# A four-layer pipeline kernel on one core: new instruction orders, PSUM banks and loop cut

## The chip, the cores and the metric

The kernel runs on one core of a Trainium2 chip. The metric is device time in microseconds (us) of one launch; the median of three runs before the change is 1585.02 us (1582.53 to 1585.47). Smaller is better.

## The reference

64 sequences of 128 tokens with 256 channels pass through four residual blocks, each behind a layer norm. `h` is the block input after the norm:

```python
x = x + out(groupnorm(retention(xpos(h@Wq), xpos(ctx@Wk), ctx@Wv)) * silu(h@g + b))  # stage a: 16 heads, decay mask
x = x + sigmoid(hr@Wr) * (relu(hk@Wk)**2 @ Wv)          # stage b: hr, hk mix each token with the one before
x = x + out(softmax(q k^T / 4) v)                       # stage c: 16 heads, queries from h, keys and values from ctx
x = x + (silu(h@Wg) * (h@Wu)) @ Wd                      # stage d: hidden size 768
```

Everything is float32. The kernel keeps that precision by splitting operands into a high part (fp32r) and the remainder (low part), and adds three matrix products: high by high, high weight-low, and low by high.

## The kernel before

The 64 sequences are handled as 32 groups of two (`GS = 2`), so each tile is 128 partitions by 512 elements. The work is a software pipeline over three groups. Body `k` handles group `u = k` in stage a, `j = k-1` in stages b and c, `i = k-2` in stage d, and the first steps of `n = k+1` (its layer norm, and the transposes `x_T` and `ctx_T`). Bodies -1, 0 and 1 fill the pipeline and are unrolled, bodies 2 to 30 are a hardware loop of 29 passes (`Fori(LOOP, REST)`), bodies 31, 32 and 33 drain it.

Every engine has its own `body(k)`: a list of steps written out by hand in the order in which the engine runs them. TensorE (PE), ScalarE (ACT), VectorE (DVE), GpSimd (POOL) and SyncE (SP, which issues the DMAs) each run their list in order and meet only at semaphores. Nothing reorders at run time: an instruction that waits holds all that stands behind it on its engine.

PE writes to the eight PSUM banks. `BANK_ITEMS` lists for each bank the results that use it in turn, with the lag of each: an item may be written when the one before it in the list has been read (`drained`). The table thus decides which reads a matmul waits for.

The steps that matter below, by name:

- On PE: `a_q`, `a_k`, `a_v`, `a_gate`, `a_out`, `b_key`, `b_recept`, `b_mix`, `c_q`, `c_k`, `c_v`, `c_out` are products of 8 matmuls (`token_major`, `channel_major`), each with a `_lo` half of 4. `d_hidden(i, h)` are 8 matmuls with a `_lo` of 4 for each of six slices h of the hidden layer, `d_down` 4 and 2. `*_T` are four 128x128 transposes each. `a_scores` and `c_scores` multiply 32-row pieces (24 matmuls for one sequence, and 8 more in `c_less_max`), `c_rough` makes rough scores for the softmax maximum, `a_attend` and `c_attend` write 32 columns at a time (32 matmuls).
- On ACT: `c_exp` (line 1147), four for each sequence, `osb` (1067: copies an attention result out of its bank), `d_th` and `d_h_hi` (1155, 1162), `x_hi` and `qv_high` (high parts; 1022, 1034).
- On DVE: `low` (low parts, 1337), `a_decay` (1404, four for each sequence), `c_max` (1475), `a_qv_low` (1378), `a_k_low` (1387), `b_mixed` (1458), `b_x2` (1465), `stats` (1326, 1330), `a_gate` (1355), `a_yg` (1425), `d_h` (1507, 1509).
- On POOL: the layer norms (`norm`), `a_gn` (the Newton steps of the group norm), `d_h_lo` and other low parts.

`CD.p` holds the four exponentials of one sequence; those of sequence 1 may be written only when `c_attend` of sequence 0 has read them, which `c_exp(j, 1, 0)` waits for.

Of the kernel before, what the change touches and what calls it, by code (L numbers as in the profile page):

```python
# [59 lines left out]
        ["ctx_T", -1]],  # L60
    "bank4": [["k", 0], ["x3_T", 2], ["a_score7", 0], ["rough1", 1], ["max_T", 1], ["a_y_T", 0], ["c_score4", 1],
        ["x1_T", 0], ["c_o1", 1]],
    "bank5": [["key", 1], ["gate", 0], ["hidden0", 2], ["c_k", 0], ["c_score1", 1], ["a_out", 0], ["x_T", -1]],
    "bank6": [["c_out", 2], ["k_T", 0], ["a_score6", 0], ["rough0", 1], ["rough7", 1], ["d_acc", 2]],
    "bank7": [["q", 0], ["recept", 1], ["a_score0", 0], ["a_score4", 0], ["rough2", 1], ["hidden3", 2], ["c_score7", 1]],
# [78 lines left out]
def build(nc, io):  # L144
    ctx = ExitStack()
    with ctx:
# [166 lines left out]
        def _(sp):  # L313
# [26 lines left out]
            def body(k):  # L340

                n = group(k + 1)
                i = group(k - 2)
# [41 lines left out]
            mask(1)  # L385
# [10 lines left out]
        def _(pe):  # L396
# [470 lines left out]
            def body(k):  # L867
# [5 lines left out]
                if u is not None:  # L873
                    a_q(u)
                if i is not None:
                    c_o_T(i, 1)
                if u is not None:
                    a_q_lo(u)
                if j is not None:
                    b_key(j)  # L880
                if i is not None:
                    c_y_T(i)
                if j is not None:
                    b_key_lo(j)
                if u is not None:
                    a_k(u)
                    a_k_lo(u)
                if i is not None:
                    c_out(i)
                    c_out_lo(i)  # L890
                if u is not None:
                    a_q_T(u)
                if j is not None:
                    b_recept(j)
                    b_recept_lo(j)
                    b_mix(j)
                    b_mix_lo(j)
                if u is not None:
                    a_gate(u)
                    a_k_T(u)  # L900
                    a_v(u)
                    a_v_lo(u)
                if i is not None:
                    x3_T(i)
                if u is not None:
                    a_gate_lo(u)
                    a_scores(u, 0)
                if i is not None:
# [55 lines left out]
                if i is not None:  # L964
                    d_hidden_lo(i, 5)
                if j is not None:
                    c_attend(j, 0)
                    c_scores(j, 1)
                    c_less_max(j, 1)
                if i is not None:  # L970
                    d_down(i, 3)
                    d_down_lo(i, 3)
                if n is not None:
                    x_T(n)
                if i is not None:
                    d_down(i, 4)
                if j is not None:
                    c_o_T(j, 0)
                if i is not None:
                    d_down_lo(i, 4)  # L980
                if n is not None:
                    ctx_T(n)
                if i is not None:
                    d_down(i, 5)
                if u is not None:
                    x1_T(u)
                if i is not None:
                    d_down_lo(i, 5)
# [951 lines left out]
```

## Time and profile before

| what | value |
|---|---|
| median of three runs | 1585.02 us |
| the profiled execution | 1586.83 us |
| its span, first to last instruction | 1584.9 us |
| busy PE, DVE, ACT, POOL over the span | 96%, 81%, 60%, 60% |
| mean granted clock of PE | 0.978 of full speed |
| DMA | 33.20 MB, mean 21 GB/s |

The profile gives each engine's busy time and, in rows of one instruction or several alike, start, duration and what it had waited for. A matmul's end is modelled, so PE is best read from start to start. The times of before come in three parts: filling up to 107.4 us, the loop of 29 passes up to 1463.9 us, and draining up to 1584.9 us.

### The profile page before, as it was taken

The numbers are of one execution on the slowest core, as the hardware profiler recorded it, in microseconds if no ns is written. First come the engines' busy times: TensorE is split into PE (matmuls) and PEld (weight loads), VectorE is DVE, ScalarE is ACT, GpSimd is POOL, SyncE is SP. The second block draws the span as 40 slices with busy tenths as digits, with TensorE's granted clock in tenths as the row PEclk, the third lists the DMA queues.
The fourth block names the chain that finished last, engine by engine and source line by source line (L and its number), as shares of the span: only waits on it lengthen the run. The fifth ranks groups of instructions, "written<-read, shape, count | busy, mean of one in ns | idle before, by whom it ended". The sixth has DMA issues, their size and how long they took to land.

```text
span 1584.9 us, 51563 instructions
## 1 busy us (share of the span) xinstructions
PE 1515.3 (96%) x18178; PEld 1408.6 (89%) x18178; DVE 1289.4 (81%) x2745; ACT 946.1 (60%) x1811; POOL 951.9 (60%) x1642
## 2 busy tenths in 40 slices
PE   5689999999999999999999999999999999999986
PEld 4579999999999999999999999999999999999976
DVE  6668888888888888888888888888888888888852
ACT  4356665666656566666566665656666656666542
POOL 3545666666566666566666656666656666765642
PEclk8789999999999999999999999999999999999988
DMA  6000000000000000000000000000000000000000
GB/s 217 1 15 22 13 20 20 20 7 20 20 13 20 20 7 20 20 13 20 20 20 7 20 20 13 20 20 9 18 20 13 20 20 20 7 20 20 2 8 14
DMA packets 29500, 33.20 MB, mean 21 GB/s; under 512 B 2272, under 2 KB 27168, under 8 KB 29344
## 3 DMA queue, kind: packets, MB, share of 16 engines
q1 hardware_dynamic: 29472, 32.81, 6.3%
q8 instruction: 19, 0.31, 0.1%
q14 instruction: 9, 0.07, 0.0%
HBM read 24.42 MB, written 8.39 MB: 21 GB/s over the span
## 4 chain that ended last, share of the span: by engine, by line
PE 76%; POOL 9%; DVE 6%; ACT 4%; issue 3%; DMA 1%; POOLq 1%; SPq 1%; DVEq 0%; ACTq 0%
PE bank L428 18%; PE bank L412 13%; PE bank L435 9%; PE bank L445 8%; PE bank L419 5%; PE bank L791 4%; PE bank L590 4%; PE bank L855 3%; PE bank L459 3%; DVE ab_t L1425 2%; POOL gn_sq L1762 2%; PE bank L863 2%; PE bank L480 2%; POOL gn_var L1760 2%; POOL gn_rstd L1764 2%
## 5 line engine op out<-in xcount | busy, mean ns | idle before, releaser
L1771 POOL TENSOR_TENSOR h_lo<-cd_t,h_hi 128x256 fp32r<-128x256 f32 x192 | 152.9, 805 | 216.9 <-ACT h_hi L1162 216.9
L1147 ACT ACTIVATE cd_p<-bank,kcols 128x512 f32<-128x512 f32 x256 | 188.9, 779 | 19.7 <-PE bank L773 19.7
L1404 DVE TENSOR_TENSOR ab_p<-bank,decay 128x512 f32<-128x512 f32 x256 | 158.6, 681 | 20.7 <-PE bank L590 20.3
L1475 DVE TENSOR_REDUCE mx<-bank 128x4 f32<-128x512 f32 x256 | 158.9, 683 | 15.1 <-PE bank L731 12.2
L412 PE MATMUL bank<-cd_x_hi,d_gate_hi 128*128 128x256 f32 x384 | 112.6, 315 | 3.1 <-ACT cd_x_hi L1022 1.6
L1507 DVE SCALAR_TENSOR_TENSOR cd_t<-cd_t,bank 128x256 f32<-128x256 f32 x192 | 79.8, 416 | 39.8 <-ACT cd_t L1155 36.5
L1155 ACT ACTIVATE cd_t<-bank 128x256 f32<-128x256 f32 x192 | 72.9, 380 | 62.1 <-PE bank L419 62.0
L855 PE MATMUL bank<-d_down_hi,h_hi 128*128 128x256 f32 x384 | 108.2, 304 | 0.5 <-ACT h_hi L1162 0.5
L412 PE MATMUL bank<-cd_x_hi,d_up_lo 128*128 128x256 f32 x384 | 101.3, 285 | 0.0
L412 PE MATMUL bank<-cd_x_hi,d_up_hi 128*128 128x256 f32 x384 | 101.1, 283 | 0.0
L412 PE MATMUL bank<-cd_x_hi,d_gate_lo 128*128 128x256 f32 x384 | 100.8, 284 | 0.0
L855 PE MATMUL bank<-d_down_lo,h_hi 128*128 128x256 f32 x384 | 99.7, 282 | 0.0
L1781 POOL TENSOR_TENSOR cd_k_lo<-ab_qk,cd_k_hi 128x512 fp32r<-128x512 f32 x32 | 41.7, 1303 | 77.3 <-ACT cd_k_hi L1096 77.3
L1509 DVE TENSOR_TENSOR cd_t<-bank,cd_t 128x256 f32<-128x256 f32 x192 | 81.5, 425 | 6.6
L1737 POOL TENSOR_TENSOR ab_p<-cd_p 128x512 f32<-128x512 f32 x64 | 84.3, 1317 | 2.5 <-DVE cd_p L1370 2.5
L863 PE MATMUL bank<-d_down_hi,h_lo 128*128 128x256 f32 x384 | 85.0, 302 | 0.3
L412 PEld LDWEIGHTS bank<-cd_x_hi,d_gate_hi 128*128 128x128 f32 x384 | 73.2, 191 | 12.1 <-issue 2.2
L1162 ACT ACTIVATE h_hi<-cd_t 128x256 fp32r<-128x256 f32 x192 | 76.2, 414 | 11.2 <-DVE cd_t L1509 9.2
L419 PE MATMUL bank<-cd_x_lo,d_gate_hi 128*128 128x256 f32 x384 | 80.8, 292 | 0.0
L855 PEld LDWEIGHTS bank<-d_down_hi,h_hi 128*128 128x128 f32 x384 | 72.5, 189 | 7.3 <-issue 6.5
L419 PE MATMUL bank<-cd_x_lo,d_up_hi 128*128 128x256 f32 x384 | 77.0, 282 | 0.0
L590 PE MATMUL bank<-ab_p,ab_v 128*32 128x128 f32 x2048 | 70.9, 280 | 5.0 <-DVE ab_p L1404 4.8
(273 smaller groups left out, 5609.6 us busy)
## 6 DMA issues: line engine op xcount, KB each, us to landing
xin<-in_x SPq DMA_DIRECT2D x32, 256.0 KB, 2.7
cin<-in_ctx SPq DMA_DIRECT2D x32, 256.0 KB, 2.9
out_x<-cd_xb SPq DMA_DIRECT2D x32, 256.0 KB, 2.2
decay<-in_decay SPq DMA_DIRECT2D x1, 1024.0 KB, 7.9
d_gate_landed<-in_d_gate SPq DMA_DIRECT2D x1, 768.0 KB, 6.9
d_up_landed<-in_d_up SPq DMA_DIRECT2D x1, 768.0 KB, 8.3
d_down_landed<-in_d_down SPq DMA_DIRECT2D x1, 768.0 KB, 9.7
bias<-in_bias SPq DMA_DIRECT2D x1, 512.0 KB, 8.9
```

What stands on the lines that cost most here:

```text
L412: pe.matmul(bank[:, o * 256:(o + 1) * 256], w[:, c, col:col + P], x_hi[:, c, :], start=(o == 0 and c == 0 and w is W[n][0]), stop=False, s ...
L419: ins = pe.matmul(bank[:, o * 256:(o + 1) * 256], W[n][0][:, c, col:col + P], x_lo[:, c, :], start=False, stop=(c == NC - 1), skip_group_c ...
L428: pe.matmul(bank[:, s * D:(s + 1) * D], x_hi[:, c, s * P:(s + 1) * P], w[:, c, :], start=(s == 0 and c == 0 and w is W[n][0]), stop=False, ...
L435: ins = pe.matmul(bank[:, s * D:(s + 1) * D], x_lo[:, c, s * P:(s + 1) * P], W[n][0][:, c, :], start=False, stop=(c == NC - 1), skip_group ...
L445: ins = pe.transpose(bank[:, o:o + P], src[:, s * D + c * P:s * D + (c + 1) * P], ident[:])
L590: ins = pe.matmul(o[32 * g:32 * g + 32, (c * GS + s) * P:(c * GS + s + 1) * P], v, AB.p[:, g, c, par, :], start=(par == 0), stop=(par == 1 ...
L855: pe.matmul(acc[:, s * D:(s + 1) * D], h_hi[:, i % 2, s * P:(s + 1) * P], w, start=(i == 0 and s == 0 and w is w_hi), stop=False, skip_gro ...
L863: ins = pe.matmul(acc[:, s * D:(s + 1) * D], h_lo[:, i % 2, s * P:(s + 1) * P], w_hi, start=False, stop=(i == NHC - 1), skip_group_check=True)
L1147: act.activation(flat(CD.p[:, g]), bank[:], ACT.Exp, bias=kcols[:, s, 1:2], scale=kcols[:, s, 0:1]).then_inc(r.drained(f"c_score{4 * s + g ...
L1404: dve.tensor_tensor(AB.p[:, g].rearrange("k c a q -> k c (a q)"), bank[:].rearrange("k (c n) -> k c n", c=NC), decay[:].rearrange("k (c h) ...
L1475: dve.tensor_reduce(mx[:].rearrange("q (c g) s a -> q g s c a", g=4)[:, g, s], bank[:].rearrange("q (c a k) -> q c a k", c=NC, a=2), AX_X, ...
L1771: pool.tensor_tensor(h_lo[:, i % 2, :], CD.t1[:, half_], raw(h_hi[:, i % 2, :]), ALU.subtract).then_inc(S["d_h_lo"].sem, 1)
```

## The change

The five orders and the bank table are replaced. The set of steps is the same, and each has the same operands; what differs is where they stand, which bank they use, and where the loop is cut. Body `k` now ends with `a_q`, `a_k`, `a_q_T`, `a_k_T` of group `k+1`, `b_key`, `b_recept`, `b_mix` of group `k` and `c_o_T(1)`, `c_y_T`, `c_out` of group `k-1`, which stood at the head of the next body before. The loop still has 29 passes. Cut to its core:

```diff
-    "bank0": [["a_score1", 0], ["a_score5", 0], ["rough3", 1], ["hidden2", 2], ["c_score2", 1], ["c_o0", 1], ["c_v", 0]],
+    "bank0": [["a_score3", 0], ["a_score4", 0], ["hidden2", 2], ["rough7", 1], ["c_k", 0], ["x_T", -1], ["c_score5", 1],
+        ["ctx_T", -1], ["c_out", 1], ["k_T", -1]],
...
 # SP: the mask of a group is loaded one body later
-                    mask(n)
+                if u is not None:
+                    mask(u)
...
 # PE: the steps at the head of the body go to its end
-                    a_q(u)
-                    c_o_T(i, 1)
-                    a_q_lo(u)
-                    b_key(j)
-                    c_y_T(i)
...
+                    a_v(u)
                     a_gate(u)
+                    a_v_lo(u)
+                    a_gate_lo(u)
                     x3_T(i)
...
                     c_scores(j, 1)
                     c_less_max(j, 1)
+                    c_attend(j, 0)
+                    a_q(n)
...
 # ACT: exponentials of sequence 1
-                    c_exp(j, 1, 2)
-                    c_exp(j, 1, 0)
+                    c_exp(j, 1, 0)
+                    osb(j, "c_o0", CD.o_sb[0])
+                    c_exp(j, 1, 1)
+                    c_exp(j, 1, 2)
+                    c_exp(j, 1, 3)
...
 # ACT, body 0 only: weights are split ahead of a_k_hi, values and osb
+                    weight_high("c_v")
                     a_k_hi(u)
-                    weight_high("c_v")
+                    weight_high("b_k")
+                    weight_high("b_r")
                     values(u)
...
 # POOL
+                    if lives(u - 1):
+                        pool.wait_ge(*S["b_x2"].after(u - 1))
                     a_xb(u)
```

Three places in the order. The first is PE near the end of a pass, where the attention results of group j, the context of group n and the normed input of group u (`ab_t1`) are transposed. Before, four matmuls of `d_down` stand between two transposes:

```order
L445 MATMUL bank3<-ident,cin 128x128 [waits ctx_in]
L445 MATMUL bank3<-ident,cin 128x128 x3
L855 MATMUL bank6<-d_down_hi,h_hi 128x256 [waits d_h_hi]
L855 MATMUL bank6<-d_down_lo,h_hi 128x256
L855 MATMUL bank6<-d_down_hi,h_hi 128x256
L855 MATMUL bank6<-d_down_lo,h_hi 128x256
L627 REGISTER_ALU
L445 MATMUL bank4<-ident,ab_t1 128x128 [waits b_xhat,bank4_drained]
L445 MATMUL bank4<-ident,ab_t1 128x128 x3
L863 MATMUL bank6<-d_down_hi,h_lo 128x256 [waits d_h_lo]
```

Now three transposes of four (`c_o_T(0)`, `ctx_T`, `x1_T`) stand together, straight ahead of `c_attend(j, 1)`:

```order
L481 MATMUL bank5<-ident,cd_qk 128x128 [waits bank5_drained]
L481 MATMUL bank5<-ident,cd_qk 128x128 x3
L446 MATMUL bank0<-ident,cin 128x128 [waits ctx_in,bank0_drained]
L446 MATMUL bank0<-ident,cin 128x128 x3
L446 MATMUL bank1<-ident,ab_t1 128x128 [waits b_xhat,bank1_drained]
L446 MATMUL bank1<-ident,ab_t1 128x128 x3
L792 MATMUL bank6<-cd_p,cd_v 32x128 [waits bank7_drained,bank6_drained,bank0_drained,bank3_drained]
L792 MATMUL bank6<-cd_p,cd_v 32x128 x15
L429 MATMUL bank1<-c_v_hi,c_hi 128x256 [waits a_c_hi,bank1_drained]
```

What moved: the `d_down` matmuls are ahead of the transposes now, and `c_v` comes behind the attend.

The second place is ACT at the exponentials (`cd_p`, one bank of scores each) of stage c. Before, the copy of the first attend (`cd_qk<-bank0`) stands ahead of the exponentials of sequence 1:

```order
L1147 ACTIVATE cd_p<-bank0,kcols 128x512 [waits bank0_filled]
L1147 ACTIVATE cd_p<-bank3,kcols 128x512 [waits bank3_filled]
L1162 ACTIVATE h_hi<-cd_t1 128x256 [waits d_down,bank7_drained]
L1162 ACTIVATE h_hi<-cd_t1 128x256 [waits d_down,bank1_drained]
L1067 ACTIVATE cd_qk<-bank0 128x512 [waits bank0_filled]
L1155 ACTIVATE cd_t1<-bank2 128x256 [waits bank2_filled,d_h_lo]
L1147 ACTIVATE cd_p<-bank3,kcols 128x512 [waits bank3_filled]
L1147 ACTIVATE cd_p<-bank4,kcols 128x512 [waits bank0_filled,bank4_filled]
L1162 ACTIVATE h_hi<-cd_t1 128x256 [waits d_down,bank2_drained]
L1147 ACTIVATE cd_p<-bank1,kcols 128x512 [waits bank1_filled]
L1087 ACTIVATE xs<-bank4 128x4x128 [waits bank4_filled]
L1147 ACTIVATE cd_p<-bank7,kcols 128x512 [waits bank7_filled]
```

Now the four of sequence 1 stand behind a wait for bank5, which the attend of sequence 0 fills:

```order
L1144 ACTIVATE cd_p<-bank5,kcols 128x512 [waits bank5_filled]
L1159 ACTIVATE h_hi<-cd_t1 128x256 [waits d_down,bank1_drained]
L1144 ACTIVATE cd_p<-bank3,kcols 128x512 [waits bank5_filled,bank3_filled]
L1064 ACTIVATE cd_qk<-bank5 128x512 [waits bank5_filled]
L1144 ACTIVATE cd_p<-bank0,kcols 128x512 [waits bank0_filled]
L1144 ACTIVATE cd_p<-bank6,kcols 128x512 [waits bank6_filled]
L1144 ACTIVATE cd_p<-bank7,kcols 128x512 [waits bank7_filled]
L1084 ACTIVATE xs<-bank1 128x4x128 [waits bank1_filled]
```

What moved: the attend of sequence 0 now comes after the scores of sequence 1, so all four exponentials and the copy lie between the two attends.

The third place is DVE where a group's stage a begins: low parts of queries and keys, then stage b's end, gate, the low part of stage d's input (`cd_x_lo`) and the decay products. Before:

```order
L1330 BN_AGGR d_mv<-d_stats 128x2 [waits d_stats] x2
L1378 SCALAR_TENSOR_TENSOR ab_qv_lo<-bank1,cols,ab_qv_hi 128x4x128 [waits a_qv_hi]
L1378 SCALAR_TENSOR_TENSOR ab_qv_lo<-bank1,cols,ab_qv_hi 128x4x128
L1458 SCALAR_TENSOR_TENSOR ab_p<-ab_t2,bank3 128x512 [waits bank7_drained,bank3_filled]
L1465 TENSOR_TENSOR x2<-ab_xb,ab_p 128x512 [waits c_xhat,c_xb,bank3_drained]
L1326 BN_STATS cd_stats<-x2 128x6 [waits b_x2]
L1326 BN_STATS cd_stats<-x2 128x6
L1330 BN_AGGR cd_mv<-cd_stats 128x2 [waits c_stats] x2
L1387 TENSOR_TENSOR ab_k_lo<-bank6,ab_k_hi 128x512 [waits a_k_hi]
L1355 TENSOR_TENSOR ab_t2<-bank5,bias 128x512 [waits bank5_filled]
L1337 TENSOR_TENSOR cd_x_lo<-bank4,cd_x_hi 128x512 [waits d_x_hi,bank4_filled]
L1404 TENSOR_TENSOR ab_p<-bank7,decay 128x512 [waits bank7_filled]
```

Now:

```order
L1323 BN_AGGR d_mv<-d_stats 128x2 [waits d_stats] x2
L1388 TENSOR_TENSOR cd_v<-bank1,bias 128x32x16 [waits bank6_filled,bank1_filled]
L1371 SCALAR_TENSOR_TENSOR ab_qv_lo<-bank2,cols,ab_qv_hi 128x4x128 [waits a_qv_hi]
L1371 SCALAR_TENSOR_TENSOR ab_qv_lo<-bank2,cols,ab_qv_hi 128x4x128
L1451 SCALAR_TENSOR_TENSOR ab_p<-ab_t2,bank3 128x512 [waits bank6_drained,bank3_filled]
L1380 TENSOR_TENSOR ab_k_lo<-bank0,ab_k_hi 128x512 [waits a_k_hi]
L1458 TENSOR_TENSOR x2<-ab_xb,ab_p 128x512 [waits c_xhat,c_xb,bank3_drained]
L1319 BN_STATS cd_stats<-x2 128x6 [waits b_x2]
L1319 BN_STATS cd_stats<-x2 128x6
L1323 BN_AGGR cd_mv<-cd_stats 128x2 [waits c_stats] x2
L1348 TENSOR_TENSOR ab_t2<-bank7,bias 128x512 [waits bank7_filled]
L1330 TENSOR_TENSOR cd_x_lo<-bank6,cd_x_hi 128x512 [waits d_x_hi,bank6_filled]
```

What moved: `cd_v` (the values of stage c) has come in ahead of `ab_qv_lo`, and `ab_k_lo` has gone ahead of `x2`. On PE, `b_mix`, `b_recept` and the transposes that feed this list are now much closer to the matmuls that wait for its end.

## Rows read from the trace of the kernel before

**Rows 1.** Busy time by stretch: us, busy us of each engine, clock, DMA share, GB/s.
```profile
154.20:1463.90 1309.70, 1301.56 (x15908) 1214.75 (x15904) 1113.32 (x2381) 815.53 (x1568) 824.99 (x1428) 1.00 0.05 17
0.00:107.40 107.40, 66.25 (x670) 57.98 (x670) 68.08 (x132) 45.77 (x76) 45.51 (x83) 0.78 0.25 86
1463.90:1584.90 121.00, 100.95 (x1043) 92.50 (x1036) 68.34 (x149) 55.64 (x111) 52.08 (x80) 0.91 0.03 9
```

**Rows 2.** Loads of x, the loop's address step: shortest/median/longest ns, first and last start.
```profile
L324 SPq MOVE xin<-in_x x29: 29/29/29, 125.7 to 1435.4; - x29
```

**Rows 3.** Waits of PE between 125.7 and 1435.4 us: total, times, longest.
```profile
PE bank L445 <- DVE ab_t L1425: 8.1, 28, 0.3
```

**Rows 4.** Timeline of PE in one pass: start, us, line, operands, count, idle before.
```profile
783.77 0.40 PE L419 MATMUL bank<-cd_x_lo,d_up_hi 128*128 128x256 f32 x2
784.11 1.08 PE L590 MATMUL bank<-ab_p,ab_v 128*32 128x128 f32 x32
785.12 0.39 PE L724 MATMUL bank<-mask_add,sel 32*128 32x512 bf16 x4
...
785.68 0.39 PE L412 MATMUL bank<-c_hi,c_k_hi 128*128 128x256 f32 x1
785.90 0.28 PE L412 MATMUL bank<-c_hi,c_k_lo 128*128 128x256 f32 x1
...
796.11 0.28 PE L855 MATMUL bank<-d_down_lo,h_hi 128*128 128x256 f32 x1
796.68 0.63 PE L445 MATMUL bank<-ident,ab_t 128*128 128x128 f32 x4 [0.29 <-DVE ab_t L1425]
...
815.29 0.64 PE L435 MATMUL bank<-c_out_hi,cd_y 128*128 128x256 f32 x4
815.77 0.60 PE L445 MATMUL bank<-ident,ab_p 128*128 128x128 f32 x4
816.12 0.36 PE L428 MATMUL bank<-b_r_hi,cd_x_hi 128*128 128x256 f32 x1
816.33 0.28 PE L428 MATMUL bank<-b_r_lo,cd_x_hi 128*128 128x256 f32 x1
...
825.36 0.60 PE L445 MATMUL bank<-ident,cd_qk 128*128 128x128 f32 x4
825.89 0.51 PE L459 MATMUL bank<-ab_qv_hi,ab_k_hi 32*128 32x256 f32 x8
```

**Rows 5.** Timeline of ACT in the same pass.
```profile
785.25 0.60 ACT L1067 ACTIVATE ab_qk<-bank 128x512 f32<-128x512 f32 x1
...
802.67 1.45 ACT L1147 ACTIVATE cd_p<-bank,kcols 128x512 f32<-128x512 f32 x2 [0.30 <-PE bank L773]
...
816.41 1.27 ACT L1034 ACTIVATE ab_qv_hi<-bank,cols 128x512 fp32r<-128x512 f32 x2 [1.10 <-PE bank L445]
```

**Rows 6.** Timeline of DVE in the same pass.
```profile
795.43 1.11 DVE L1425 TENSOR_TENSOR ab_t<-ab_p 128x512 f32<-128x512 f32 x1
...
817.72 1.41 DVE L1378 SCALAR_TENSOR_TENSOR ab_qv_lo<-bank,cols,ab_qv_hi 128x512 fp32r<-128x512 f32 x2
...
820.08 0.69 DVE L1465 TENSOR_TENSOR x<-ab_xb,ab_p 128x512 f32<-128x512 f32 x1
820.80 0.75 DVE L1326 BATCH_NORM_STATS2 cd_stats<-x 128x6 f32<-128x256 f32 x2
...
821.81 0.66 DVE L1387 TENSOR_TENSOR ab_k_lo<-bank,ab_k_hi 128x512 fp32r<-128x512 f32 x1
...
824.22 2.47 DVE L1404 TENSOR_TENSOR ab_p<-bank,decay 128x512 f32<-128x512 f32 x4
```

**Rows 7.** Timeline of ACT while the pipeline fills.
```profile
21.14 0.60 ACT L1063 ACTIVATE ab_k_hi<-bank 128x512 fp32r<-128x512 f32 x1 [0.92 <-PE bank L445]
25.04 0.63 ACT L1182 ACTIVATE c_v_hi<-c_v_landed 128x512 fp32r<-128x512 f32 x1 [3.29 <-DMA c_v_landed<-in_c_v]
...
36.32 0.58 ACT L1067 ACTIVATE ab_qk<-bank 128x512 f32<-128x512 f32 x1
```

More of the change, by code:

```diff
@@ L54 @@
 BANK_ITEMS = {
[5 rows of a table removed]
[L60 to L65, printed above, removed]
+    "bank0": [["a_score3", 0], ["a_score4", 0], ["hidden2", 2], ["rough7", 1], ["c_k", 0], ["x_T", -1], ["c_score5", 1],
+        ["ctx_T", -1], ["c_out", 1], ["k_T", -1]],
+    "bank1": [["a_score0", 0], ["c_x_T", 1], ["rough1", 1], ["hidden5", 2], ["a_out", 0], ["x1_T", 0], ["c_v", 0]],
+    "bank2": [["hidden0", 2], ["c_q", 1], ["d_acc", 2], ["key", 0], ["q_T", -1]],
+    "bank3": [["a_score7", 0], ["rough3", 1], ["rough4", 1], ["c_score0", 1], ["c_score4", 1], ["c_o_T1", 1], ["k", -1],
+        ["mix", 0]],
[3 rows of a table added]
+        ["recept", 0]],
+    "bank7": [["gate", 0], ["hidden1", 2], ["rough0", 1], ["hidden3", 2], ["max_T", 1], ["a_y_T", 0], ["c_score7", 1]],
 }
@@ L992, in body @@
                 if j is not None:
-                    c_attend(j, 1)
+                    c_o_T(j, 1)
+                if n is not None:
+                    a_q_lo(n)
+                if u is not None:
+                    b_key(u)
+                if j is not None:
+                    c_y_T(j)
+                if n is not None:
+                    a_k(n)
+                    a_k_lo(n)
+                if u is not None:
+                    b_key_lo(u)
+                if j is not None:
+                    c_out(j)
+                    c_out_lo(j)
+                if u is not None:
+                    b_recept(u)
+                    b_recept_lo(u)
+                if n is not None:
+                    a_q_T(n)
+                    a_k_T(n)
+                if u is not None:
+                    b_mix(u)
+                    b_mix_lo(u)
             pe.wait_ge(ident_in, 16)
@@ L1628, in body @@
                     c_max(j, 1, 1)
+                    c_max(j, 1, 2)
                     c_max(j, 1, 0)
[L1630 to L1641 removed]
                 if i is not None:
@@ L1644, in body @@
                 if u is not None:
-                    low(u, "a_y_T", "a_y_hi", flat(AB.y[:, 1]), flat(AB.y[:, 0]))
-                    c_masks(u)
+                    a_sg(u)
+                if j is not None:
+                    c_parts(j)
                 if i is not None:
@@ L1649, in body @@
                 if u is not None:
+                    a_y(u)
+                    a_yg(u)
+                if i is not None:
+                    d_h(i, 5)
+                if u is not None:
+                    low(u, "a_y_T", "a_y_hi", flat(AB.y[:, 1]), flat(AB.y[:, 0]))
+                if beginning(k, -1):
+                    weight_low("a_k")
+                    weight_centred()
+                if n is not None:
+                    low(n, "x_T", "a_x_hi", flat(AB.x_lo), flat(AB.x_hi))
+                if u is not None:
+                    c_masks(u)
                     residual(u, AB, "a")
@@ L1667, in body @@
                     b_shift(u)
+                if j is not None:
+                    c_y(j, 1)
+                if beginning(k, -1):
+                    weight_low("a_v")
+                if n is not None:
+                    if lives(n - 1):
+                        dve.wait_ge(*r.full(n - 1, "c_v"))
+                    low(n, "ctx_T", "a_c_hi", flat(c_lo), flat(c_hi))
+                if beginning(k, -1):
+                    dve.wait_ge(rope_in, 16)
+                if n is not None:
+                    a_rotate(n, 0)
+                if j is not None:
+                    low(j, "c_y_T", "c_y_hi", flat(CD.y[:, 1]), flat(CD.y[:, 0]))
+                if n is not None:
+                    a_rotate(n, 1)
+                if u is not None:
+                    b_k2(u)
+                if j is not None:
+                    residual(j, CD, "c")
             dve.memset(half[:], -0.5).then_inc(dve_const, 1)
```

317 lines of the change are left out of this document (125 added, 192 removed), and 7 rows, old and new, of the table BANK_ITEMS.

## The prediction

> **What bounds the kernel now.** I read the busy time by stretch first. In the loop PE is busy for 1301.56 of 1309.70 us, DVE for 1113.32, ACT and POOL for some 820, at full granted clock, and DMA has a share of 0.05 [rows 1]. So the loop is PE's, and 92% of the time is loop. Next the length of a pass: the 29 address steps of the load of x lie (1435.4 - 125.7) / 28 = 46.78 us apart [rows 2]. Then PE's waits inside the loop: one only, 8.1 us in 28 times, for the product that `a_y_T` transposes [rows 3]. Last, PE's timeline from start to start. A plain matmul takes 0.12 us (four in 815.77 - 815.29 = 0.48), four transposes 0.35 (815.77 to 816.12), an attend 1.01 (784.11 to 785.12). And PE loses time where its kind of work changes: the first matmul behind a transpose takes 0.21 (816.12 to 816.33), so 0.09 is lost; the first behind 32-row work 0.22 (785.68 to 785.90), so 0.10; the two matmuls ahead of an attend 0.34 for 0.24 (783.77 to 784.11), again 0.10; four transposes straight ahead of 32-row scores 0.53, so 0.18, no more than for the two steps apart. At `a_y_T` a matmul and the wait take 0.57 (796.11 to 796.68), so the visible 0.29 really costs 0.45 [rows 4]. Before the loop PE works 66 of 107 us, behind it 101 of 121 [rows 1]; these two stretches are chains of waits.
>
> **The change, PE alone.** The matmuls are the same, so the loop differs in losses and waits.
> - Changes of kind. Before, 13 sets of transposes each stand alone: 12 are left for a plain matmul (12 x 0.09) and one for scores (0.18), and six times plain matmuls lead into 32-row work or an attend (6 x 0.10): 1.86 us. After, transposes stand in nine runs: five left for plain matmuls (0.45), four for scores or an attend (0.72), and three plain entries (0.30): 1.47. A transpose straight ahead of an attend is not in the trace; it lies between 0 and 0.25, and I take the 0.18 of scores. The ways out of 32-row work are as many in both orders. Gain 0.4, between 0.1 and 0.7.
> - `a_y_T`. In the new order its input is ready: by the same kind of count as below, the last `c_max` ends 3.0 us behind `c_rough(1)`, then one `d_h`, the gate product, the parts, another `d_h`, `a_y` and `a_yg` take some 4.5 us, and PE has 7.7 us of matmuls in between. The 0.45 goes; if one of these steps slips by 0.4, part of it stays.
>
> Without new waits a pass would be 46.78 - 0.39 - 0.45 = 45.94 us. I laid the blocks end to end from `a_v` at 0: `x3_T` 2.86, `d_hidden_lo(0)` 5.37, `c_x_T` 7.28, `c_attend(0)` 29.81, `x1_T` 33.53, `c_attend(1)` 34.07, `c_o_T(1)` 36.61, `c_out_lo` from 41.80 to 42.28, `q_T` 43.71 to 44.07, `b_mix_lo` ends 45.94.
>
> **What is late next.** I looked in turn at each of PE's waits; two come out late.
> - The exponentials. `c_attend(0)` is through at 30.82, ACT starts 0.13 behind an attend (785.25 against 785.12 [rows 4, 5]): 30.95. Four exponentials and a copy follow. Two take 1.45 [rows 5], and I take 0.78 for one alone, so the step is 0.67; the copy, 0.60 long, overlaps its successor in the same way: 0.50. The last exponential starts at 30.95 + 0.67 + 0.50 + 2 x 0.67 = 33.46 and ends at 34.25. With 0.14 to PE (DVE's product ended at 795.43 + 1.11 = 796.54, and `a_y_T` began at 796.68 [rows 4, 6]) `c_attend(1)` starts at 34.39, against 34.07: 0.32 lost. Bounds: 0.1 if the exponentials overlap more, 0.6 if another ACT step cuts in. The cover before was the second set of scores, which stood behind the first attend and now stands ahead of it.
> - The head of a pass. `q_T` is through at 44.07; ACT starts 0.29 later and needs 1.27 for both halves [rows 5], with `b_th` ahead of it: 45.67. DVE then runs: `a_qv_low` 45.70, 1.41 long; `b_mixed` 47.1, `a_k_low` 47.7, `b_x2` 48.3, 0.72 to the statistics, 1.01 for these (820.80 to 821.81), gate 50.1, low part of stage d's input 50.7, which ends at 51.4 [rows 6]. Less a pass of 45.94, and 0.14 for the way, that is 5.5 against 5.37: 0.15 to 0.2 lost. The four decays (2.47 [rows 6]) then end at 8.0 against 7.81 for `a_attend(0)`: together 0.2. Bounds 0 and 0.7: seven steps in a row, each good to 0.1.
>
> Queued behind both waits is all of PE, which everything else waits for. The others keep 0.1 us or more by the same count: `x1_T` (the norm of stage b is done as it is wanted), `c_x_T` (POOL's norm done at 7.2 against 7.28 and the stall), `c_rough(1)` (third `c_max` in time by nothing: I add 0.05), `first_stats` (x lands at 7.8, wanted at 8.6). The load of x waits for `a_xb`, which now waits for `b_x2`; the mask comes a body later and is wanted only in the next. POOL's `c_xb` waits for the store of the group before, but `b_xk_lo` behind it has 1.5 us to spare.
> A pass: 45.94 + 0.32 + 0.2 + 0.05 = 46.5. Gain 0.28 x 29 = 8.1 us.
>
> **A rule against it.** The losses of rows 4 stand where 32-row work and transposes begin and end. The Trainium skill, TensorEngine Tiling (Array Packing), Key Properties, says that a change of tiling mode drains TensorE. By that rule alone only the modes count, of which there are as many runs in both orders, and the 0.4 would be nothing; the 0.09 behind a transpose of full size speaks against so narrow a reading.
>
> **Filling and draining.** In body 0 ACT now splits `c_v` ahead of `a_k_hi`. The latter ran at 21.14, while `c_v` started at 25.04, when it had landed [rows 7]: 4 us later. The other weights come ahead of `values` and of the first copy (36.32), and DVE has two weight splits ahead of the decays. Following the first group, the copy comes at about 41, so 5 us late. Given back: `x_T` and `a_q` of the next group stand earlier and fill idle time, 1.1 to 2 us in bodies 0 and 1 each. Sum +3, between -1 and +9. Draining: ACT has the four exponentials of a sequence in one piece, so the last group's attends come closer, and some changes of kind go: -1.5, a guess from the order, between -4 and +3.
> Sum: -8.1 + 3 - 1.5 = -6.6. The profiled execution of 1586.83 would be 1580.2; its span is 1.9 shorter than its time, and that stays. On the median of 1585.02, which lies 1.8 below the profiled one, it is 1578.4.
>
> **The rivals.**
> 1. Neither wait is late. For it: each is late by less than the error of its chain. Against: both chains come out on the late side. A pass of 46.0: 29 x 0.78 = 22.6 less, 1585.0 - 22.6 + 1.5 = 1564. Chance 0.15.
> 2. Slower: the head of the pass. DVE has 39.8 us of work in a pass, and its list from `a_qv_low` to the decays has no gap, so whatever makes one of its steps late (POOL at the same SBUF data, ACT's `a_k_hi`) is late in full at `a_attend(0)`, and the second stall comes on top. With 0.5 more a pass is 47.0: 29 x 0.22 = 6.4, and +1.5, 1593. It decides from 0.8 us of waits in a pass, against my 0.57. Chance 0.23.
> 3. The losses at changes of kind stay as they are (the rule above, worked out from rows as 0.39 more): a pass of 46.9, +3.5 and +1.5, 1590. Chance 0.07.
> 4. Filling takes it all: the first group 9 us late and nothing given back; 1585. Chance 0.10.
>
> **How the numbers follow.** My forecast has 0.45, with its own range 1572 to 1584. A change of 0.2%, 3.2 us, is what measurement can tell, so faster means under 1581.9. Faster: 0.15, plus 0.43 of my 0.45, plus a little of rival 4: 0.59. Slower: rivals 2 and 3 nearly whole, 0.27. Between: 0.14. The range reaches from rival 1 to rival 2: 1564 to 1593.
>
> **What would show it.** The loads of x 46.5 us apart. PE's waits in the loop: `a_y_T` gone, and in its place `c_attend` of stage c on the exponentials (idle some 0.3 each pass) and `d_hidden_lo(0)` or `a_attend` on DVE (0.2). The steps at changes of kind fewer. The first copy of `a_o` at about 41 us and not at 36.3. The forecast is wrong if a third wait shows up in every pass, if the one on DVE is above 0.5, or if the transposes ahead of the attend cost more than 0.25.

## The result, and the profile after

The changed kernel takes 1630.6 us (median of 4 runs, 1626.77 to 1631.35); the kernel before took 1584.94 in the runs made beside it. The ratio is 1.0286, 95% interval 1.0267 to 1.0305: 2.9% slower. Forecast were 1578.4 and a range of 1564 to 1593, so both the sign and the range were wrong.

First the length of a pass, from the loads of x in the trace after (times in ns, first and last start in us), the answer to [rows 2]:

```profile
L324 SPq MOVE xin<-in_x x29: 29/29/29, 126.1 to 1470.9; - x29
```

(1470.9 - 126.1) / 28 = 48.03 us, against 46.78 before and 46.5 forecast. Because the cut of the loop moved, I compare the filling and the draining at one and the same step: the copy of stage a's values out of PSUM, `values(u)` on ACT, for the third group and for the last, 29 passes apart. It starts at 120.58 and 1476.99 before, at 124.43 and 1517.17 after.

| part | before | after | difference | forecast |
|---|---|---|---|---|
| start to `values` of group 2 | 120.58 | 124.43 | +3.9 | +3 |
| 29 passes | 1356.41 | 1392.74 | +36.3 | -8.1 |
| `values` of group 31 to the end | 107.9 | 111.5 | +3.6 | -1.5 |

So 36 of the 44 us are in the loop. The waits of PE in it (us in total, times, longest), the answer to [rows 3]:

```profile
PE bank L446 <- DVE cd_qk L1491: 31.1, 28, 1.1
```

Two shorter ones in each pass, ahead of the second attend of stage c (L792) and of `a_scores` (L460), stand as "issue", that is without a releaser; over the whole execution they are

```profile
PE bank L460 <- issue: 7.1, 31, 0.5
PE bank L792 <- issue: 5.4, 31, 0.2
```

The wait of `a_y_T` is gone, as forecast, and a new one of 1.1 us stands in every pass: PE waits to transpose `cd_qk` (`c_y_T`) until DVE's `c_y(1)` (L1491) has written it. DVE in one pass (start, us, line, operands, idle before):

```profile
829.49 0.69 DVE L1431 TENSOR_TENSOR ab_t<-xs 128x512 f32<-128x512 f32 x1 [0.62 <-ACT xs L1084]
830.22 0.88 DVE L1435 SCALAR_TENSOR_TENSOR ab_qk<-ab_t,cols,xs 128x256 f32<-128x256 f32 x2
831.01 2.97 DVE L1435 SCALAR_TENSOR_TENSOR ab_t<-ab_t,cols,xs 128x256 f32<-128x256 f32 x2
833.91 0.24 DVE L1488 RECIPROCAL rz<-bank 128x16 f32<-128x16 f32 x1
834.19 0.42 DVE L1491 TENSOR_TENSOR cd_qk<-bank,rz 128x256 f32<-128x256 f32 x1
834.53 0.68 DVE L1330 TENSOR_TENSOR c_lo<-bank,c_hi 128x512 fp32r<-128x512 f32 x1
```

POOL and PE in the same stretch:

```profile
830.67 1.59 POOL L1727 TENSOR_TENSOR cd_xb<-x,bias 128x512 f32<-128x512 f32 x1 [2.81 <-DMA out_x<-cd_xb]
832.22 1.48 POOL L1778 TENSOR_TENSOR cd_k_lo<-ab_qk,cd_k_hi 128x512 fp32r<-128x512 f32 x1
834.79 1.30 POOL L1783 TENSOR_TENSOR cd_x_lo<-ab_t,cd_x_hi 128x512 fp32r<-128x512 f32 x1 [1.09 <-ACT cd_x_hi L1089]
...
831.54 0.60 PE L481 MATMUL bank<-ident,cd_t 128*128 128x128 f32 x4
...
834.67 0.66 PE L446 MATMUL bank<-ident,cd_qk 128*128 128x128 f32 x4 [1.11 <-DVE cd_qk L1491]
```

`b_shift`, the DVE step that mixes each token with the one before it, ends with two pairs of `scalar_tensor_tensor`, alike in everything but their output. The first pair takes 0.88 us, the second 2.97, 1.5 us for each of its two instructions. Beside the second, and for just as long, POOL runs `c_xb` and `b_xk_lo`, which read SBUF too, and they also are longer than elsewhere (1.59 and 1.48 against 1.30). `c_xb` stands there because it waited 2.8 us for the store of the group before. `c_y(1)`, whose input PE had written by 831.9, is queued behind the pair. Every instruction of the second pair reads two operands of SBUF. `c_lo<-bank,c_hi`, which reads one operand of SBUF and one of PSUM, takes 0.68 us at 834.53 with a POOL instruction beside it that keeps its 1.30.

### The profile page after: what moved, and what is told of

Its sections match the earlier page's. It is cut to its first block, busy times and chain, and to the rows that moved or that the text cites. A ratio compares the mean times of both kernels' runs of the same rounds, so it can differ in the third digit from the quotient of the medians.

```text
span 1628.7 us, 51651 instructions
## 1 busy us (share of the span) xinstructions
PE 1519.7 (93%) x18178; PEld 1404.1 (86%) x18178; DVE 1339.1 (82%) x2745; ACT 955.3 (59%) x1811; POOL 960.0 (59%) x1642
## 4 chain that ended last, share of the span: by engine, by line
PE 82%; DVE 11%; ACT 3%; issue 2%; POOL 1%; DMA 1%; SPq 0%; POOLq 0%; DVEq 0%; ACTq 0%
PE bank L413 16%; PE bank L429 15%; PE bank L446 8%; PE bank L420 8%; PE bank L436 7%; PE bank L856 6%; DVE ab_t L1435 5%; PE bank L591 4%; PE bank L460 4%; PE bank L864 3%; PE bank L792 2%; PE bank L467 2%; PE bank L472 2%; PE bank L725 1%; DVE ab_t L1431 1%
## 5 line engine op out<-in xcount | busy, mean ns | idle before, releaser
L1768 POOL TENSOR_TENSOR h_lo<-cd_t,h_hi 128x256 fp32r<-128x256 f32 x192 | 141.2, 735 | 212.0 <-ACT h_hi L1159 207.9
L1144 ACT ACTIVATE cd_p<-bank,kcols 128x512 f32<-128x512 f32 x256 | 181.5, 783 | 41.1 <-PE bank L792 40.6
L1159 ACT ACTIVATE h_hi<-cd_t 128x256 fp32r<-128x256 f32 x192 | 80.7, 420 | 73.6 <-DVE cd_t L1502 55.8
L413 PE MATMUL bank<-cd_x_hi,d_gate_hi 128*128 128x256 f32 x384 | 107.3, 301 | 1.7 <-ACT cd_x_hi L1019 1.6
L1727 POOL TENSOR_TENSOR cd_xb<-x,bias 128x512 f32<-128x512 f32 x32 | 50.4, 1574 | 87.6 <-DMA out_x<-cd_xb 87.6
L1435 DVE SCALAR_TENSOR_TENSOR ab_t<-ab_t,cols,xs 128x256 f32<-128x256 f32 x64 | 88.8, 1427 | 0.0
L1506 DVE SCALAR_TENSOR_TENSOR cd_xb<-bank,cd_xb 128x512 f32<-128x512 f32 x32 | 22.1, 692 | 79.8 <-PE bank L864 79.8
L864 PE MATMUL bank<-d_down_hi,h_lo 128*128 128x256 f32 x384 | 77.5, 283 | 0.2
```

The source lines that it names most:

```text
L413: pe.matmul(bank[:, o * 256:(o + 1) * 256], w[:, c, col:col + P], x_hi[:, c, :], start=(o == 0 and c == 0 and w is W[n][0]), stop=False, s ...
L864: ins = pe.matmul(acc[:, s * D:(s + 1) * D], h_lo[:, i % 2, s * P:(s + 1) * P], w_hi, start=False, stop=(i == NHC - 1), skip_group_check=True)
L1144: act.activation(flat(CD.p[:, g]), bank[:], ACT.Exp, bias=kcols[:, s, 1:2], scale=kcols[:, s, 0:1]).then_inc(r.drained(f"c_score{4 * s + g ...
L1435: dve.scalar_tensor_tensor(rows(dst)[:, GS * c:GS * c + GS, :], rows(AB.t1[:])[:, GS * c:GS * c + GS, :], cols[:, COL[mu] + c:COL[mu] + c ...
L1768: pool.tensor_tensor(h_lo[:, i % 2, :], CD.t1[:, half_], raw(h_hi[:, i % 2, :]), ALU.subtract).then_inc(S["d_h_lo"].sem, 1)
```

## The experiments

Each kernel's pass is read from `values(u)` as above; times are medians, with the ratio to the kernel before from the same chip. Its medians there were 1586.2 us (e1 to e4), 1583.6 (e5 to e8) and 1583.3 (e11); e9 and e10 have one run each, beside one of before at 1586.6.

| kernel | pass | time | ratio (95%) |
|---|---|---|---|
| before | 46.77 | 1584.9 | 1 |
| after | 48.03 | 1630.6 | 1.0286 (1.0267 to 1.0305) |
| e1: `c_xb` later on POOL | 46.73 | 1592.6 | 1.0035 (1.0013 to 1.0056) |
| e2: `c_y(1)` between the pairs | 47.10 | 1603.9 | 1.0109 (1.0088 to 1.0130) |
| e3: before, POOL busy beside `b_shift` | 46.93 | 1591.7 | 1.0036 (1.0025 to 1.0048) |
| e4: `a_q_lo` ahead of the attend | 48.04 | 1629.4 | 1.0278 (1.0256 to 1.0300) |
| e5: e1 and e4 | 46.56 | 1585.2 | 1.0008 (0.9999 to 1.0017) |
| e6: e1 and another bank | 46.41 | 1583.9 | 0.9998 (0.9988 to 1.0007) |
| e7: e1, e4 and the bank | 46.40 | 1581.4 | 0.9985 (0.9973 to 0.9996) |
| e8: e7 and the filling | 46.39 | 1581.4 | 0.9987 (0.9975 to 0.9999) |
| e9: e7, transposes apart | 46.38 | 1577.4, one run | |
| e10: e1, waits in another order | 46.58 | 1580.2, one run | |
| e11: before, `a_y_T` filled | 46.62 | 1581.9 | 0.9986 (0.9977 to 0.9995) |

### Is it the collision? e1, e2, e3

e1, on POOL:

```diff
-                if j is not None:
-                    c_xb(j)
                 if u is not None:
                     b_xk_lo(u)
                     b_xr_lo(u)
+                if j is not None:
+                    c_xb(j)
```

Expected: 

> The changed kernel with one step moved on POOL alone: c_xb (x2 + bias, 128x512, L1727) stands behind b_xr_lo and no longer between the norm of stage b and b_xk_lo. No other engine's order differs. Collision theory: DVE's second pair of b_shift (L1435, two inputs in SBUF, 2.97 us for two) is slow because c_xb and b_xk_lo read SBUF on POOL in the same 3 us. Then the pair goes back to 0.9 us, c_y(1) is 2 us earlier, PE's wait of 1.11 us at c_y_T goes, and a pass falls from 48.03 to 46.9 us: 31 x 1.1 = 34 us less, 1596 us. Rival, the order of DVE or the pair itself: nothing on DVE is moved, the pair keeps its 2.97 us and the time its 1630 us.

Measured: a pass of 46.73 and 1592.6 us. With one step of POOL moved, 6.4 us are left of the 45.7 (1592.6 against 1586.2 for the kernel before on that chip). In the trace of e1, DVE and then POOL:

```profile
816.25 0.88 DVE L1435 SCALAR_TENSOR_TENSOR ab_qk<-ab_t,cols,xs 128x256 f32<-128x256 f32 x2
817.05 0.88 DVE L1435 SCALAR_TENSOR_TENSOR ab_t<-ab_t,cols,xs 128x256 f32<-128x256 f32 x2
818.25 0.26 DVE L1488 RECIPROCAL rz<-bank 128x16 f32<-128x16 f32 x1 [0.32 <-PE bank L481]
818.54 0.43 DVE L1491 TENSOR_TENSOR cd_qk<-bank,rz 128x256 f32<-128x256 f32 x1
...
820.81 0.69 DVE L1330 TENSOR_TENSOR cd_y<-bank,cd_y 128x512 fp32r<-128x512 f32 x1
...
817.95 1.31 POOL L1778 TENSOR_TENSOR cd_k_lo<-ab_qk,cd_k_hi 128x512 fp32r<-128x512 f32 x1 [4.05 <-ACT cd_k_hi L1093]
819.22 1.30 POOL L1783 TENSOR_TENSOR cd_x_lo<-ab_t,cd_x_hi 128x512 fp32r<-128x512 f32 x1
820.48 1.31 POOL L1727 TENSOR_TENSOR cd_xb<-x,bias 128x512 f32<-128x512 f32 x1
```

The pair is back at 0.88, DVE now waits for PE ahead of `c_y(1)`, and `c_xb` costs nothing where it runs beside DVE instructions with one operand in PSUM (0.69 at 820.81, as anywhere).

e2 leaves POOL alone and moves a step of DVE:

```diff
-                    b_shift(u)
+                    b_shift(u, 0)
                 if j is not None:
                     c_y(j, 1)
+                if u is not None:
+                    b_shift(u, 1)
```

(`b_shift(u, 0)` is the difference and the first pair, `b_shift(u, 1)` the second pair.)

Expected: 

> The changed kernel with one step moved on DVE alone: c_y(1) stands between the two pairs of b_shift; POOL as it was. Collision theory: the second pair is still slow (some 3 us, with c_xb and b_xk_lo beside it), but only xr_hi and b_xr_lo wait for it, which have 2 us to spare; c_y_T's wait goes, a pass of 46.9 to 47.2, 1596 to 1605 us. If the slow pair costs through what comes behind it on DVE too (low parts of the context, rotations, k2), the pass keeps 0.5 us or more of the 1.1: 1613 us or more. If the pair comes back to 0.9 us with POOL's order unchanged, the collision theory is wrong.

Measured: a pass of 47.10, 1603.9 us; the wait of `c_y_T` is gone. The pair took

```profile
823.17 1.38 DVE L1438 SCALAR_TENSOR_TENSOR ab_t<-ab_t,cols,xs 128x256 f32<-128x256 f32 x2
...
822.57 1.31 POOL L1783 TENSOR_TENSOR cd_k_lo<-ab_qk,cd_k_hi 128x512 fp32r<-128x512 f32 x1
```

It now meets the last part of one POOL instruction, not two whole ones, and is 0.5 too long, not 2.1; the 3 us that I expected for it were wrong, because I had not reckoned that the move also takes it out of `c_xb`'s way. So the price was paid in two steps: the collision makes the pair long, and the order of DVE puts PE's input behind it. Mending either takes away most. The 0.37 us that e2's pass is longer than e1's lie ahead of `b_key_lo` (0.14) and at the transposes ahead of `b_mix` (0.24); what causes them stays open.

e3 brings the collision into the kernel before:

```diff
+            def beside(j):
+                pool.tensor_tensor(beside_out[:], bias_rows(3), bias_rows(1), ALU.add)
...
                     c_kcols(j)
+                    beside(j)
```

Expected: 

> The kernel before with one operation added on POOL behind the copy of kcols: bias + bias, 128x512, into a buffer nobody reads. It runs beside b_shift (807.9 us in the trace of before), where POOL was idle, and nothing waits for it. Collision theory: the pairs of b_shift (L1443 here), 0.88 and 0.87 us, stretch by about 2 us in sum, c_y(1), which ends 0.6 us ahead of c_y_T in before, comes 1.2 us or more late, and a pass grows by 0.8 to 1.5 us: 1585 + 31 x 1.1 = 1619 us. Rival (an operation on POOL costs DVE nothing; the pair is slow in the changed kernel for what DVE itself does): 1585 us, within 2.

Measured: a pass of 46.93, and 1591.7 us, 0.36% more than before, interval 0.25 to 0.48. DVE and POOL:

```profile
811.04 2.00 DVE L1443 SCALAR_TENSOR_TENSOR ab_qk<-ab_t,cols,xs 128x256 f32<-128x256 f32 x2
812.96 0.87 DVE L1443 SCALAR_TENSOR_TENSOR ab_t<-ab_t,cols,xs 128x256 f32<-128x256 f32 x2
...
811.08 1.28 POOL L1734 TENSOR_TENSOR beside_out<-bias 128x512 f32<-128x512 f32 x1
```

One POOL instruction of 1.28 us that nobody waits for makes the pair beside it 1.12 us longer; the pair behind it is untouched. The mechanism is thus shown in both kernels. The time was over-expected (1619): one POOL instruction stretches the pair by 1.1 and not by 2, and of that 1.1 only 0.16 reaches the pass, so the old order had about 1 us of slack ahead of `c_y_T`. The Trainium skill, SBUF — State Buffer, Who interferes with whom, has the rule behind the rows: a DVE instruction with two SBUF inputs and a GpSimd instruction that reads SBUF share an interface which the first of them holds for its whole length, while the other is blocked. The traces agree: 1.5 us for each instruction of the pair beside POOL instructions of 1.5, and no effect beside DVE's readers of PSUM.

The kernel before already held such a collision, at its one wait of PE. Its `a_yg`, the product that `a_y_T` waits for, took 1.11 us [rows 6], beside a low part on POOL (first row) that takes 0.73 elsewhere in the pass; in the changed kernel, with POOL idle, the same product took 0.69 (second row):

```profile
794.82 1.17 POOL L1771 TENSOR_TENSOR h_lo<-cd_t,h_hi 128x256 fp32r<-128x256 f32 x1 [0.15 <-ACT h_hi L1162]
```

```profile
819.01 0.69 DVE L1418 TENSOR_TENSOR ab_t<-ab_p 128x512 f32<-128x512 f32 x1
```

Those 0.42 us are nearly the 0.45 that PE lost at `a_y_T`. No run took them away alone, so this is read from the rows and not shown; but the sign of the collision stood in the trace from which the prediction was made.

### What stands behind it: e4 to e7

e4 and e5 move `a_q_lo(n)` on PE; e6 and e7 change the table of banks:

```diff
                     x1_T(u)
+                if n is not None:
+                    a_q_lo(n)
                 if j is not None:
                     c_attend(j, 1)
...
-    "bank3": [["a_score7", 0],
+    "bank3": [["a_score1", 0], ["a_score7", 0],
-    "bank4": [["v", 0], ["a_score1", 0], ["a_score5", 0],
+    "bank4": [["v", 0], ["a_score5", 0],
```

Expected of e4: 

> The changed kernel with one block moved on PE alone: a_q_lo of the next group (four matmuls, 0.47 us) stands between x1_T and c_attend(1), not behind c_o_T(1). Theory that the exponentials cost 0.45 us a pass at c_attend(1): the time between x1_T and the attend (0.77 us where 0.35 + 0.1 would do) is filled, the attend keeps its start, and what follows comes 0.47 earlier as far as c_o_T(1) lets it. But c_y_T waits for DVE, whose c_y(1) stands behind the slow pair: as long as that is so, the 0.45 us comes out as a longer wait at c_y_T, 1.5 in place of 1.1, and the time stays at 1630 (within 4). Rival: the wait at the attend costs in its own right, 31 x 0.4 = 12 us less, 1618.

Measured: a pass of 48.04, as after, and the wait at `c_y_T` went from 1.1 to 1.3 us. What is saved ahead of a wait only lengthens it.

Expected of e5: 

> c_xb late on POOL as in e1 (pass 46.73, time 1592.6) and a_q_lo of the next group between x1_T and c_attend(1) on PE as in e4. Theory: with the collision away the exponentials are the next thing, 0.45 us between x1_T and the attend that hold no work; a_q_lo (0.47) fills them. A pass of 46.3, 31 x 0.42 = 13 us less than e1: 1580. Rival (the step from transposes to an attend costs that by itself): the gap stays and the pass keeps its 46.7, 1592.

Expected of e6: 

> c_xb late as in e1, and in the table of banks a_score1 in bank3 in place of bank4 (behind b_mix, ahead of a_score7; a_score5 alone behind v). Theory: PE's 0.82 us at x3_T, where 0.53 would do, is the wait of the scores for bank4, which ACT's values drains 0.5 us after a_v_lo: it goes, a pass of 46.45, 31 x 0.29 = 9 us less than e1: 1584. Rival (it waits for ACT's queries or for the low parts of DVE, or the step between kinds costs 0.8 here): nothing changes, 1592.

Expected of e7: 

> e1, e5 and e6 together: c_xb late, a_q_lo ahead of the attend, a_score1 in bank3. If the three losses are all there is, a pass is 46.0 us and the time 1592.6 - 31 x 0.71 = 1571: the new order without them, which is the floor of 45.94 of the prediction. Rival, the prediction's second stall: with PE faster the list of DVE at the head of a pass comes 0.2 to 0.7 late at d_hidden_lo(0) or a_attend(0), and a pass is 46.2 to 46.7: 1577 to 1592.

Measured: passes of 46.56, 46.41 and 46.40, which add up as follows, each number from start to start on PE. In e1 two places are too long: `x3_T` to the scores, 0.82 us, and `x1_T` to `c_attend(1)`, 0.80. What such a step costs when nothing is late shows at `c_x_T` and `a_attend(0)` in after:

```profile
801.79 0.60 PE L446 MATMUL bank<-ident,cd_qk 128*128 128x128 f32 x4
802.32 1.08 PE L591 MATMUL bank<-ab_p,ab_v 128*32 128x128 f32 x32
```

0.53 us, as forecast for transposes ahead of an attend (0.35 + 0.18). So 0.29 and 0.27 are lost, and not the 0.45 that I wrote for the attend. The bank (e6) takes away the first wholly and 0.18 of the second; `a_q_lo` (e5) fills the second, but `c_y_T` then takes 0.07 more. So e5 and e7, for which 46.3 and 46.0 were expected, missed. As these losses go, the next comes up. In e7:

```profile
820.96 2.47 DVE L1397 TENSOR_TENSOR ab_p<-bank,decay 128x512 f32<-128x512 f32 x4
...
823.12 0.60 PE L446 MATMUL bank<-ident,cd_qk 128*128 128x128 f32 x4
823.75 1.08 PE L591 MATMUL bank<-ab_p,ab_v 128*32 128x128 f32 x32
```

0.63 us for 0.53. The decays end at 823.43, later against PE than in after and e1, where nothing is lost here, so this may be the second stall of the prediction, the head of a pass, at 0.10 us. That is not shown: in e10 the decays end just as far behind the scores (4.21 us in both), and 0.22 is lost. Less these losses, e6 gives 46.41 - 0.10 - 0.09 = 46.22 us and e1 gives 46.73 - 0.29 - 0.27 = 46.17 as what the new order takes on PE when nothing is late. The prediction had 45.94.

### The floor: e9

```diff
                     d_down(i, 5)
-                    d_down_lo(i, 5)
                 if j is not None:
                     c_o_T(j, 0)
+                if i is not None:
+                    d_down_lo(i, 5)
```

Expected: 

> e7 (a pass of 46.40 in which PE waits for nothing) with one block moved on PE: d_down_lo(5), two plain matmuls, stands between the transposes of c_o_T(0) and of ctx_T and no longer ahead of both. The prediction counted a loss of 0.09 for every run of transposes, so one more run costs 0.09: a pass of 46.49. Rival, read from e7's timeline, where 0.08 to 0.09 is lost between two sets of transposes that stand together too: the loss belongs to each set and not to each run, and a pass stays at 46.40 (within 0.02).

Measured: a pass of 46.38; one more run of transposes costs nothing. The rows of e7 show why. PE, from start to start:

```profile
802.41 0.60 PE L481 MATMUL bank<-ident,cd_qk 128*128 128x128 f32 x4
802.85 0.60 PE L446 MATMUL bank<-ident,cin 128*128 128x128 f32 x4
803.28 0.60 PE L446 MATMUL bank<-ident,ab_t 128*128 128x128 f32 x4
803.64 0.73 PE L436 MATMUL bank<-a_q_hi,ab_x_lo 128*128 128x256 f32 x4
```

A set of four takes 0.44 and 0.43 us ahead of another set and 0.36 ahead of plain matmuls, of which the first then takes longer: each set loses 0.09, whether it stands alone or not.

### The order of waits: e10

```diff
             def c_attend(j, s):
-                for g in range(4):
-                    pe.wait_ge(*r.read(j, f"c_score{4 * s + g}"))
                 if s == 0:
                     pe.wait_ge(*r.read(j, "c_v"))
                 if r.reused(j, f"c_o{s}"):
                     pe.wait_ge(*r.free(j, f"c_o{s}"))
+                for g in range(4):
+                    pe.wait_ge(*r.read(j, f"c_score{4 * s + g}"))
```

and in `a_scores` the waits for the banks behind those for ACT's halves, with `a_score1` last.

Expected: 

> e1 (a pass of 46.73) with the waits of PE ahead of two steps written in another order: at c_attend the free bank first and the four banks of exponentials last, at a_scores the bank that ACT's values drains (a_score1, bank4) last. In e1 the attend starts 0.28 us behind the last exponential and the scores 0.4 behind values, where 0.10 to 0.14 is usual, and 0.20 and 0.23 of it stand as issue. Theory: PE takes its waits one after another, and those behind the one that comes last cost 0.1 each; with the late one last, up to 0.3 us of a pass goes: 46.4 to 46.6. Rival (the order in which they are written does not decide, or the issue time has another cause): 46.73 within 0.03.

Measured: a pass of 46.58, 0.15 less than e1, by nothing but the order in which waits are written. ACT's `values` and PE's scores, first after, then e10:

```profile
845.92 0.51 PE L460 MATMUL bank<-ab_qv_hi,ab_k_hi 32*128 32x256 f32 x8 [0.22 <-issue]
```

```profile
821.85 0.60 ACT L1026 ACTIVATE ab_v<-bank 128x512 f32<-128x512 f32 x1 [2.03 <-PE bank L436]
...
822.58 0.51 PE L460 MATMUL bank<-ab_qv_hi,ab_k_hi 32*128 32x256 f32 x8
```

In the changed kernel `values` ran from 844.90 to 845.50 and the scores began 0.42 later; in e10 it ends at 822.45 and they begin 0.13 later. At the attend the gap behind the last exponential went from 0.28 in e1 to 0.14; at `a_attend(0)` 0.22 came back. That PE takes its waits one by one and pays for those behind the late one fits this; which wait the chip takes when, the trace does not show, so it is argued and not shown. For the same reason it stays open how much of e6's 0.33 is the bank itself and how much the changed list of waits.

### Filling and draining: e8

```diff
 # ACT, body 0: c_v behind a_k_hi, b_k and b_r behind values
+                if u is not None:
+                    a_k_hi(u)
                 if beginning(k, 0):
                     weight_high("c_v")
-                if u is not None:
-                    a_k_hi(u)
+                    act.wait_ge(v_zero, 1)
+                if u is not None:
+                    values(u)
...
                 if beginning(k, 0):
                     weight_high("b_k")
                     weight_high("b_r")
-                    act.wait_ge(v_zero, 1)
-                if u is not None:
-                    values(u)
...
 # DVE, body 0: behind the decays of the first sequence
-                    weight_low("b_r")
-                    weight_low("b_v")
```

Expected: 

> e7, and in body 0 the weight splits where they were in the kernel before: on ACT c_v behind a_k_hi, b_k and b_r behind values; on DVE b_r and b_v behind the first sequence's decays. Same passes as e7. Theory that these splits hold the first group up: first copy of a_o at 36.5 to 38 us in place of 40.6, time 3 us under e7. Rival (the matmuls of filling wait for the weights to land and for a low clock, so an earlier first group is given back): as e7, within 1.5.

Measured: 1581.4 us, as e7. The first `values` comes 3.9 us earlier (24.86 against 28.79) and that of the third group at 122.61 against 122.57: all is given back, and the first copy came at 39.5, not at 37. So the moved weight splits are not what makes filling 2 to 4 us longer than before. Draining differs with the clock. The stretch from the last `values` to the end in the traces of before, of after and of e10 (busy us by engine, granted clock, DMA share, GB/s):

```profile
1477.00:1584.90 107.90, 87.85 (x928) 79.45 (x926) 56.17 (x122) 49.80 (x101) 41.79 (x69) 0.90 0.03 9
```

```profile
1517.20:1628.70 111.50, 89.51 (x928) 79.80 (x926) 57.61 (x126) 49.81 (x100) 42.43 (x70) 0.87 0.03 8
```

```profile
1473.90:1578.30 104.40, 83.20 (x928) 74.37 (x926) 56.71 (x126) 49.74 (x100) 42.16 (x70) 0.97 0.03 9
```

The same 928 matmuls in nearly the same order take 104.4 us at a mean granted clock of 0.97, 106.4 at 0.95 (e6), 108.0 at 0.92 (e9) and 111.0 at 0.87 (e7). These are one execution each of kernels that differ little there, so that the clock makes the difference is argued. Filling fits it: e1 reached its third group 4.2 us later than after, with 0.74 against 0.78 in that stretch. The draining thus differs by some 7 us between these executions, and the whole time of e1 alone spread from 1587.6 to 1596.8. The old order, at 0.93 and 0.90, drained in 105.6 (e11) and 107.9, and the new one lies between 106.4 and 108.0 at 0.95 and 0.92: read between these points, an estimate, it drains 1 to 2 us slower at one clock.

### The old order with its wait filled: e11

```diff
                     d_down(i, 2)
+                    d_down_lo(i, 2)
                 if u is not None:
                     a_y_T(u)
                 if i is not None:
                     d_hidden(i, 5)
-                    d_down_lo(i, 2)
```

Expected: 

> The kernel before with one block moved on PE: d_down_lo(2), two matmuls of 0.24 us in sum, stands ahead of a_y_T and no longer behind d_hidden(5). It fills part of the only wait of PE in the old loop, counted in the prediction as 0.45 us from start to start though 0.29 are shown as idle. Its input is ready at 796.13 in the trace of before (794.82 + 1.17, and the way), its new start is 796.22. Theory: a pass of 46.77 - 0.24 + 0 to 0.1 (a_out_lo then waits for the low part of y, which DVE ended at 799.02) = 46.53 to 46.63, 31 x 0.2 = 6 us less: 1579, as fast as the new order with its three faults mended. Rival: the chain of low parts behind a_y_T is the real bound, a_out_lo waits for all of it: 46.77, 1585.

Measured: a pass of 46.62, 1581.9 us, 0.14% faster (interval 0.05% to 0.23%). One block moved in the old order gives as much as the new order with three faults mended; both beat the kernel before by less than 0.2%.

## Why the prediction was wrong

- **The step that failed** is the sentence that `c_xb` waits for the store, "but `b_xk_lo` behind it has 1.5 us to spare". It asked when POOL would be done and who waited for it, and not what runs on DVE meanwhile. The durations of before were carried over as if each engine had its own. It was put at nothing, and the runs showed 1.29 us a pass in its place (48.03 against e1's 46.73), some 37 us in 29 passes: `c_xb` and `b_xk_lo` made DVE's second pair 2.1 us longer, and `c_y(1)`, for which `c_y_T` waits, stood behind it.
- Rival 2 named "POOL at the same SBUF data" as a cause on the slow side, but at the head of the pass and with 0.5 us. The mechanism was the right one; place and price were not: DVE at the end of the pass, twice the price and more. The head of the pass came in time in after and in e1. In e6, e7 and e10, whose scores no longer began late, 0.1 to 0.2 us is lost at `a_attend(0)`; the size is about as forecast, the cause is not shown.
- **Changes of kind.** Forecast was a gain of 0.39 us a pass. Before without its wait is 46.77 - 0.45 = 46.32, the new order without waits 46.17 to 46.22: 0.10 to 0.15, at the lower bound. The count took runs of transposes where the loss belongs to each set (e9). The 0.18 ahead of an attend, which no row of before showed, was right. Rival 3, no gain here, was nearly the case, but by a loss for each set, not for each change of tiling.
- **The wait of `a_y_T`** went, as forecast. Its 0.45 was not tested in full: in e11 a block of 0.24 gave 0.15.
- **The exponentials.** Forecast 0.32 late, measured 0.24 in after (0.77 from `x1_T` to the attend, for 0.53) and 0.27 in e1. The chain on ACT was right: the last exponential ends 4.42 us behind the start of the first attend in e1 and in e6 alike (814.78 - 810.36, 806.03 - 801.61), and 4.44 was forecast. What PE has to do meanwhile was not, 4.43 us against 4.26, so the chain explains about half of the loss; 0.18 of it went in e6 with that chain unchanged, and 0.13 with e10's order of waits.
- **A wait not forecast**: the scores for bank4 behind `values`, 0.3 us. The text went through the engines' chains and not through the table of banks.
- **A pass without the collision** was thus forecast as 46.5 and measured as 46.73: the floor was 0.23 to 0.28 too low, all of it in the changes of kind, and the waits, 0.29 + 0.27, are of the forecast size, 0.57, though one of them is another than named. That the sum of the waits came out is luck.
- **Filling**: +3.9 for +3, and the first copy at 40.61 for 41. The sum came out and its working did not: e8 puts the weight splits back and gains nothing at the third group, so the +3.9 has another cause, which stays open. **Draining**: +3.6 for -1.5, outside its bounds; a part may be the clock, 0.87 against 0.90.

## What to carry to other kernels

Before a step of POOL is moved, list what DVE runs at its new time: two SBUF operands on DVE beside a POOL instruction that reads SBUF make DVE wait out what is left of the POOL instruction (0.5, 1.1 and 2.1 us a pair here), and if PE's input is queued behind, PE pays. A step that waits for a DMA sits wherever the DMA ends, so it is best placed behind the steps that others need, as in e1. And when one wait is mended, the next is often a tenth behind it: in such a kernel count on the second, and on the clock at both ends, before a small gain is promised.

## What the runs showed of the hardware

The price of a collision goes by how much of the POOL instructions a DVE instruction meets: 480 ns became 1525 for each of two beside two of POOL, the pair that met one of POOL took 1.12 us more (e3), the pair that met the last 0.7 us of one took 0.5 more (e2), and a DVE pair that starts first keeps its time while the POOL instruction gets longer (0.88 at 830.22, with `c_xb` at 1.59 for 1.30). The order in which the waits of two steps are written was worth 0.15 us a pass (e10). And the draining of nearly the same program took from 104.4 to 111.0 us as the granted clock went from 0.97 to 0.87, which sets how small a difference between two kernels of this kind can be seen.
